# A graph kernel on one core: the second pass's spreads read their weights from PSUM

## The chip, the cores and the metric

One core of a Trainium2 chip runs the kernel. The metric is the device time of one execution in microseconds. Engines are named as in the profile: PE is TensorE, DVE is VectorE, ACT is ScalarE, POOL is GpSimd, SP is SyncE; PEld is TensorE's loading of weights.

## The reference

Four graph layers over 3125 nodes of 128 features and 50000 edges, sorted by destination (dst). Each is a residual: x = x + layer(max(layernorm(x), 0)). Layer 0 is a weighted sum over a node's edges, layer 1 a mean over neighbours with two products, layer 3 a diffusion of nine steps. Layer 2, in which the change lies, runs two stacks of two graph layers and takes the larger result of the two:

```
for i in range(2):
    x1 = _gat_layer(x1, src, dst, W, a_s, a_d, concat=i != 1)
    x2 = _rel_gcn_layer(x2, src, dst, edge_weight, gcn_params[i])
return jnp.maximum(x1, x2)

_gat_layer, for each of 8 heads:
    e = leaky_relu(es[src] + ed[dst], 0.2)
    att = _seg_softmax(e, dst, n)
    out = segment_sum(att[:, None] * Wh[src], dst)
_rel_gcn_layer:
    norm = w / maximum(segment_sum(w, dst)[dst], 1e-16)
    agg = segment_sum(norm[:, None] * h[src], dst); relu(agg)
```

For each edge there are nine weights: eight for the heads' attention and one for the edge weight. The second of the two rounds (i = 1) is the second pass.

## The kernel before

Edges are cut into 392 chunks of 128, one edge a partition, and chunks into 49 batches of 8 (BC). Three edge passes run one after the other: layer 0, the first pass of layer 2 (`layer2_rows`), and the second (`layer2_edges`, lines 2005 to 2430). After them comes the diffusion, in which TensorE is nearly always busy. Each pass gathers the source rows of each chunk with an indirect DMA that GpSimd issues (helper at L234; 392 a pass, tables h_table, value_table, gat_table). In the second pass a row has 264 words: the first table's 128, 8 logits, and another 128. The rows go into a ring of 40 chunks (G); a gather waits until the sums of the chunk 40 before it are done (`e2_mm`).

Because edges are sorted, the destinations of a chunk lie in a window of 16 nodes (WIN), with a 17th column for an edge run shared with the next chunk. For each batch the steps are, engine by engine:

- VectorE: `one_hot` (L2106) marks which window column each edge belongs to; `expand` (L2121), `logits` (L2131, L2133) add the destination's and the gathered source's terms; `scans` (L2141, L2147) and `maxima` (L2155 to L2166) find each segment's maximum; `flags` (L2115).
- ScalarE: `windows_alone` (L2343, L2346) copies the one-hots and puts the shared column in; `turned`, `logits_turned` (L2358), `masks`, `expo` (L2362); `turned_back` (L2368) puts the batch's softmax numerators from PSUM into A; `high_part` (L2374) rounds A to bf16.
- VectorE: `split` (L2185 to L2189) makes the middle and low bf16 parts of A, waiting on `e2_hi`, `e2_rest` and `e2_mid` in turn.
- For each chunk VectorE's `spread` (L2176) multiplies the one-hot (17 columns, bf16, in the arena) by the chunk's nine weights (A, f32, in the arena) into a ring of 7 tiles S of 9 x 17 columns. The arena is the kernel's one large SBUF tensor.
- For each chunk TensorE's `sums` multiplies the gathered rows by the spread (L2292 for the heads, L2293 for the edge weight) and the three parts of the weights by the one-hots (L2295, which waits for `split`), into a PSUM bank; then filler matmuls (L2236) follow. TensorE's `exchange` (L2268 to L2273) waits for the scans of two batches on.
- A PSUM bank takes the sums of three chunks in a row (PER = 3), a group, whose windows overlap by a column. There are four banks in turn (4, 5, 6, 1). ScalarE's `keep_shared` (L2381, L2382) takes the last column of a finished group, VectorE's `share` (L2195, L2196) adds it into the next group's first, and ScalarE's `store` (L2393, L2396) copies each chunk's 16 columns into ACC and SACC at the window's place, seven chunks behind the sums. The first chunk of a group waits until the bank's former group is stored (`e2_sacc`).

The order on each engine is written out by hand: periods p of ten slots q, one batch starting a period; a chunk's spread stands at the slot in `chunk_at`, its sums and stores two slots later (`sums_at`). First spreads of batch b stand at p = b + 3, q = 1, right behind the one-hot of batch b + 3 (q = 0); ScalarE has `windows_alone(b + 3)` at that q = 0, after `turned_back(b)` and `high_part(b)` at q = 9 of the period before. While the pass goes on, the nodes whose sums are complete are taken through their products (`EndNodes`, L2777 to L2867), in the same slots; VectorE's adds of these are at L2818 to L2825.

In the first pass the same kind of spread (L1759) reads its weights from PSUM banks:

```
a8 = weights_back(b)[:, j * H:(j + 1) * H]
e.tensor_tensor(rows, rows, a8.unsqueeze(2).broadcast_to([P, H, K]), ALU.mult).then_inc(e2_spread, 1)
```

Of the kernel before, what the change touches and what calls it, by code (L numbers as in the profile page):

```python
# [8 lines left out]
ALU = mybir.AluOpType  # L9
# [4 lines left out]
P = 128  # L14
# [7 lines left out]
H = 8  # L22
# [114 lines left out]
def build(nc, a, out):  # L137
    ctx = ExitStack()
    with ctx:
# [1372 lines left out]
        e2_windows = sem("e2_windows")  # L1512
        of_windows = [sem(f"e2_windows{k}") for k in range(3)]
        e2_next, e2_masks = sem("e2_next"), sem("e2_masks")
        e2_hi, e2_rest, e2_mid, e2_split = (sem(f"e2_{k}") for k in ("hi", "rest", "mid", "split"))
# [489 lines left out]
        def layer2_edges(begin, nodes):  # L2005
# [39 lines left out]
            NBK = 4  # L2045
            bank_of = lambda c: (4, 5, 6, 1)[c // PER % NBK]
# [49 lines left out]
            def dve(e):  # L2096
# [71 lines left out]
                def spread(c):  # L2168
                    b, j = divmod(c, BC)
                    k4, k3 = b % R4, b % R3  # L2170
                    e.wait_ge(e2_a, nb0 + b + 1)
                    e.wait_ge(e2_less, nb0 + b + 1)
                    e.wait_ge(e2_windows, b + 1)
                    if c >= RS:
                        e.wait_ge(e2_mm, nc0 + c - RS + 1)
                    e.tensor_tensor(S[c % RS], OH[b % RO][:, j, :].unsqueeze(1).broadcast_to([P, H + 1, WIN + 1]),  # L2176
                                    A[k3][:, j, :].unsqueeze(2).broadcast_to([P, H + 1, WIN + 1]), ALU.mult).then_inc(e2_spread, 1)

                def split(b):
                    k3 = b % R3  # L2180
                    hi, mid, lo = (AP[k3][:, :, k, :] for k in range(3))
                    e.wait_ge(e2_hi, b + 1)
                    if b:
                        e.wait_ge(e2_split, b)
                    e.tensor_tensor(RST, A[k3], hi, ALU.subtract).then_inc(e2_rest, 1)  # L2185
                    e.wait_ge(e2_rest, b + 1)
                    e.tensor_copy(mid, RST).then_inc(e2_mid, 1)
                    e.wait_ge(e2_mid, b + 1)
                    e.tensor_tensor(lo, RST, mid, ALU.subtract).then_inc(e2_split, 1)  # L2189
# [128 lines left out]
            def act(e):  # L2318
# [56 lines left out]

                def keep_shared(g):
# [21 lines left out]
                for p in range(NBATCH + 4):  # L2398
                    for q in range(SLOTS):
                        c = sums_at.get(SLOTS * p + q)  # L2400
                        if c is not None:
                            if c % PER == 0 and c:
                                keep_shared(c // PER - 1)
                            if c >= 7:
                                store(c - 7)
# [17 lines left out]
                for c in range(NC - 7, whole):  # L2423
                    store(c)
# [1498 lines left out]
```

## Time and profile before

| | us |
|---|---|
| median of 3 runs | 2413.97 (2410.7 to 2429.18) |
| the profiled execution | 2412.31 |
| its span | 2410.6 |
| PE busy | 2070.1 (86%) |
| VectorE busy | 1441.1 (60%) |
| ScalarE busy | 1306.6 (54%) |
| GpSimd busy | 1181.3 (49%) |

Busy times are sums over all stages; the shares differ from stage to stage, and each stage is read in a view of its own stretch. The second pass begins with its first gather at 1166 us and ends with its last stores at 1722 us. In rows, "idle before" is the time the engine stood still before the instruction, with what ended it.

### The profile page before, as it was taken

To read this page: it belongs to the slowest core of one execution; us is meant where nothing else is said; L and a number is where in the kernel's file an instruction comes from. 1 tells how busy PE (TensorE), PEld (TensorE's weight loads), DVE (VectorE), ACT (ScalarE), POOL (GpSimd) and SP (SyncE) were. 2 spreads that over 40 slices of the span, in tenths; PEclk is the share of its full clock that TensorE was granted. 3 is DMA by queue.
4 is the path that set the end of the run, shared out by engine and by line. 5 is a ranking of instruction groups with operands and counts; after the bars stand their busy time and mean duration, and the time that the engine had idled before them with its cause. 6 is when DMAs were issued, how large, how long until landed. Compare 5 with 4: busy or idle time off the path is not lost.

```text
span 2410.6 us, 46852 instructions
## 1 busy us (share of the span) xinstructions
PE 2070.1 (86%) x11033; PEld 1632.3 (68%) x11098; DVE 1441.1 (60%) x5840; ACT 1306.6 (54%) x5135; POOL 1181.3 (49%) x1244
## 2 busy tenths in 40 slices
PE   2778888887387887778799999998899999999998
PEld 1456665665254454445378888887799999999997
DVE  5677778888376776766356666676533444333443
ACT  3677777776344454544245665666544444434443
POOL 2777777760477777775477777777120000000000
PEclk9996768678677878887899898899999999999999
DMA  3232333336545555554344444444730100000002
GB/s 93 60 91 77 104 102 105 104 113 169 152 123 137 140 139 139 140 140 111 103 108 105 117 114 109 115 117 107 301 103 20 31 28 28 20 16 20 28 28 67
DMA packets 195185, 236.35 MB, mean 98 GB/s; under 512 B 65600, under 2 KB 155198, under 8 KB 194782
## 3 DMA queue, kind: packets, MB, share of 16 engines
q0 software_dynamic: 50176, 131.74, 20.9%
q1 hardware_dynamic: 137924, 98.14, 13.7%
q10 hardware_dynamic: 6810, 3.40, 0.5%
q8 instruction: 100, 1.64, 0.3%
q14 instruction: 175, 1.43, 0.2%
HBM read 186.94 MB, written 46.19 MB: 97 GB/s over the span
## 4 chain that ended last, share of the span: by engine, by line
PE 46%; issue 3%; POOL 3%; DMA 1%; DVE 1%; ACT 1%; SPq 0%; DVEq 0%; ACTq 0%
PE banks L3174 11%; PE banks L3170 11%; PE banks L2236 4%; PE banks L2292 4%; PE banks L3176 4%; POOL arena L234 3%; PE banks L2780 2%; PE banks L2293 2%; PE banks L1876 2%; PE banks L2295 2%; DMA arena<-gat_table,arena 1%; PE banks L3200 1%; PE banks L2258 0%; PE banks L2268 0%; PE banks L2280 0%
## 5 line engine op out<-in xcount | busy, mean ns | idle before, releaser
L3170 PE MATMUL banks<-counts,u_parts 128*128 128x448 f32 x1323 | 488.9, 370 | 3.1 <-DVE u_parts L3307 3.1
L3174 PE MATMUL banks<-counts_even,u_parts 128*128 128x448 f32 x1323 | 485.8, 367 | 0.0
L234 POOL DMA_INDIRECT arena<-value_table,arena x392 | 376.7, 961 | 211.9 <-DMA ed_table<-arena 92.7
L234 POOL DMA_INDIRECT arena<-gat_table,arena x392 | 397.7, 1015 | 159.2 <-issue 90.3
L234 POOL DMA_INDIRECT arena<-h_table,arena x392 | 376.9, 961 | 119.5 <-issue 92.0
L3358 DVE CAST counts_even<-counts 128x448 fp32r<-128x448 bf16 x450 | 163.0, 391 | 317.5 <-PE banks L3174 288.7
L1876 PE MATMUL banks<-arena 128*128 128x265 f32 x784 | 307.1, 505 | 4.8 <-DVE arena L1759 4.1
L3170 PEld LDWEIGHTS banks<-counts,u_parts 128*128 128x128 f32 x1323 | 249.1, 188 | 24.5 <-ACT arena L2797 3.3
L3174 PEld LDWEIGHTS banks<-counts_even,u_parts 128*128 128x128 f32 x1323 | 249.2, 188 | 21.6 <-DVE counts_even L3358 0.3
L889 PEld LDWEIGHTS banks<-arena 128*128 128x128 f32 x784 | 179.6, 260 | 112.7 <-issue 103.0
L3280 ACT ACTIVATE counts_even<-counts 128x896 fp32r<-128x896 bf16 x123 | 117.4, 955 | 207.4 <-PE banks L3174 193.2
L948 ACT ACTIVATE arena<-banks 128x400 f32 x392 | 209.8, 535 | 35.9 <-DVE banks L871 18.1
L889 PE MATMUL banks<-arena 128*128 128x17 f32 x784 | 163.9, 288 | 62.1 <-DMA arena<-h_table,arena 61.1
L886 PE MATMUL banks<-arena 128*128 128x425 bf16 x392 | 177.8, 454 | 31.7 <-DVE arena L847 19.8
L1876 PEld LDWEIGHTS banks<-arena 128*128 128x128 f32 x784 | 153.0, 232 | 65.7 <-DVE arena L1759 33.9
L2236 PE MATMUL banks<-arena 128*128 128x512 bf16 (+1 forms) x540 | 182.8, 396 | 1.9 <-issue 1.0
L2292 PE MATMUL banks<-arena 128*128 128x136 f32 x784 | 178.1, 311 | 2.0 <-issue 1.8
L3283 ACT ACTIVATE counts_even<-counts 128x448 fp32r<-128x448 bf16 x204 | 117.3, 585 | 111.1 <-PE banks L3174 103.5
L2292 PEld LDWEIGHTS banks<-arena 128*128 128x128 f32 x784 | 144.9, 206 | 14.4 <-DVE arena L2176 3.0
L2176 DVE TENSOR_TENSOR arena<-arena 128x153 f32<-128x153 bf16 x392 | 118.4, 307 | 37.8 <-ACT arena L2368 36.3
L940 ACT ACTIVATE arena<-banks 128x26 f32 x392 | 78.9, 201 | 109.1 <-PE banks L889 100.9
L847 DVE TENSOR_SCALAR arena<-arena 128x425 bf16<-128x425 int16 x392 | 136.8, 349 | 0.0
(326 smaller groups left out, 4372.3 us busy)
## 6 DMA issues: line engine op xcount, KB each, us to landing
arena<-ed_table SPq DMA_DIRECT2D x784, 0.5 KB
arena<-turned_rows SPq DMA_DIRECT2D x27, 448.0 KB, 3.4
adj_rows<-arena SPq DMA_DIRECT2D x5, 2400.0 KB
counts<-adj_rows SPq DMA_DIRECT2D x1, 7200.0 KB
sums_rows<-arena SPq DMA_DIRECT2D x49, 132.5 KB
adj_rows<-arena SPq DMA_DIRECT2D x4, 1600.0 KB, 9.0
arena<-h_table,arena POOLq DMA_INDIRECT x392
arena<-value_table,arena POOLq DMA_INDIRECT x392
```

The lines of the kernel that those rows point to most:

```text
L234: return e.indirect_dma_start(into, None, table, bass.IndirectOffsetOnAxis(ap=index.bitcast(U32), axis=0))
L847: e.tensor_scalar(BY_HI_D[:, kx, 0:CC], columns[:, 0:CC], KEY[:, c:c + 1], None, ALU.is_equal).then_inc(l0_onehot, 1)
L886: e.matmul(banks[:, c % RBANK, W1:CS], BY_LO[:, kx, :], BY_HI_D[:, kx, 0:CC], start=True, stop=True, skip_group_check=True)
L889: e.matmul(banks[:, c % RBANK, 0:W1], G[:, k, :], S[:, c // BC % 2, c % BC, :], start=False, stop=True, skip_group_check=True).then_inc(l0 ...
L948: e.activation(first.of(C, j), windows_in(j)[:, 1:, 0:WIN], ACT.Copy, scale=SMALL).then_inc(l0_counted, 1)
L1876: x = e.matmul(total_in(b), OHN[c % RN], G[:, c % RING, :], start=j == 0, stop=j == BC - 1, skip_group_check=True)
L2176: e.tensor_tensor(S[c % RS], OH[b % RO][:, j, :].unsqueeze(1).broadcast_to([P, H + 1, WIN + 1]), A[k3][:, j, :].unsqueeze(2).broadcast_to( ...
L2236: e.matmul(banks[:, 7, 0:n], identb, spare[:, 0:n], start=True, stop=True, skip_group_check=True)
L2292: e.matmul(pv[:, 0:H, :], rows[:, 0:D], S[c % RS][:, 0:H, :], start=begins, stop=True, skip_group_check=True)
L3170: e.matmul(banks[:, 2 * r, 0:HALFW], weight, C_odd[:, w0:w0 + HALFW], start=start, stop=stop)
L3174: x = e.matmul(banks[:, 2 * r + 1, 0:HALFW], weight, tile(n), start=start, stop=stop)
L3358: e.tensor_copy(into, counts).then_inc(d_even_dve, 1)
```

## The change

The spreads no longer read a batch's nine weights from A in the arena. ScalarE copies A once a batch (`weights_copied`) into PSUM bank 1, after the spreads of the batch before are done, and spreads wait for that copy (`e2_near`) and read the bank. The bank is single: it holds one batch. Since bank 1 held sums in turn, three banks of sums are left (4, 5, 6), and stores follow six chunks behind the sums where they followed seven. `split` counts its own steps on VectorE's general semaphore in place of `e2_rest` and `e2_mid`.

```diff
--- before.py
+++ after.py
@@ -1510,9 +1510,10 @@
         e2_ex, e2_m1, e2_m2, e2_less, e2_exp, e2_back, e2_a = (sem(f"e2_{k}") for k in ("ex", "m1", "m2", "less", "exp", "back", "a"))
         e2_spread, e2_mm, e2_kept, e2_shared, e2_acc, e2_sacc = (sem(f"e2_{k}") for k in ("spread", "mm", "kept", "shared", "acc", "sacc"))
         e2_windows = sem("e2_windows")
+        e2_near = sem("e2_near")
         of_windows = [sem(f"e2_windows{k}") for k in range(3)]
         e2_next, e2_masks = sem("e2_next"), sem("e2_masks")
-        e2_hi, e2_rest, e2_mid, e2_split = (sem(f"e2_{k}") for k in ("hi", "rest", "mid", "split"))
+        e2_hi, e2_split = sem("e2_hi"), sem("e2_split")
         SLOTS, AFTER, LEAD, PER = 10, 11, 2, 3
 
         r2_weighed, r2_evicted, r2_stored, r2_scores = (sem(f"r2_{v}") for v in ("weighed", "evicted", "stored", "scores"))
@@ -2042,8 +2043,9 @@
             NGR = -(-NC // PER)
             last_of = lambda g: min(PER * g + PER, NC) - 1
 
-            NBK = 4
-            bank_of = lambda c: (4, 5, 6, 1)[c // PER % NBK]
+            NBK, LAG_OUT = 3, 6
+            weights_near = banks[:, 1, 0:BC * (H + 1)].rearrange("p (c h) -> p c h", h=H + 1)
+            bank_of = lambda c: (4, 5, 6)[c // PER % NBK]
             sums_in = lambda c: banks[:, bank_of(c), 0:PS].rearrange("p (h w) -> p h w", w=HS)[:, :, c % PER * WIN:c % PER * WIN + WIN + 1]
             weights_in = lambda c: banks[0:3 * (H + 1), bank_of(c), PS + c % PER * WIN:PS + c % PER * WIN + WIN + 1]
             nb0, nc0 = NBATCH, NC
@@ -2168,13 +2170,12 @@
                 def spread(c):
                     b, j = divmod(c, BC)
                     k4, k3 = b % R4, b % R3
-                    e.wait_ge(e2_a, nb0 + b + 1)
-                    e.wait_ge(e2_less, nb0 + b + 1)
+                    e.wait_ge(e2_near, b + 1)
                     e.wait_ge(e2_windows, b + 1)
                     if c >= RS:
                         e.wait_ge(e2_mm, nc0 + c - RS + 1)
                     e.tensor_tensor(S[c % RS], OH[b % RO][:, j, :].unsqueeze(1).broadcast_to([P, H + 1, WIN + 1]),
-                                    A[k3][:, j, :].unsqueeze(2).broadcast_to([P, H + 1, WIN + 1]), ALU.mult).then_inc(e2_spread, 1)
+                                    weights_near[:, j, :].unsqueeze(2).broadcast_to([P, H + 1, WIN + 1]), ALU.mult).then_inc(e2_spread, 1)
 
                 def split(b):
                     k3 = b % R3
@@ -2182,10 +2183,10 @@
                     e.wait_ge(e2_hi, b + 1)
                     if b:
                         e.wait_ge(e2_split, b)
-                    e.tensor_tensor(RST, A[k3], hi, ALU.subtract).then_inc(e2_rest, 1)
-                    e.wait_ge(e2_rest, b + 1)
-                    e.tensor_copy(mid, RST).then_inc(e2_mid, 1)
-                    e.wait_ge(e2_mid, b + 1)
+                    rest = dve_own.do(e.tensor_tensor(RST, A[k3], hi, ALU.subtract))
+                    e.wait_ge(dve_own.sem, rest)
+                    middle = dve_own.do(e.tensor_copy(mid, RST))
+                    e.wait_ge(dve_own.sem, middle)
                     e.tensor_tensor(lo, RST, mid, ALU.subtract).then_inc(e2_split, 1)
 
                 def share(g):
@@ -2373,6 +2374,13 @@
                     e.wait_ge(e2_less, nb0 + b + 1)
                     e.activation(AP[k3][:, :, 0, :], A[k3], ACT.Copy).then_inc(e2_hi, 1)
 
+                def weights_copied(b):
+                    if b:
+                        e.wait_ge(e2_spread, nc0 + BC * b)
+                    e.wait_ge(e2_a, nb0 + b + 1)
+                    e.wait_ge(e2_less, nb0 + b + 1)
+                    e.activation(weights_near, A[b % R3], ACT.Copy).then_inc(e2_near, 1)
+
                 def keep_shared(g):
                     c = last_of(g)
                     e.wait_ge(e2_mm, nc0 + c + 1)
@@ -2397,12 +2405,14 @@
 
                 for p in range(NBATCH + 4):
                     for q in range(SLOTS):
+                        if q == 1 and 3 <= p < NBATCH + 3:
+                            weights_copied(p - 3)
                         c = sums_at.get(SLOTS * p + q)
                         if c is not None:
                             if c % PER == 0 and c:
                                 keep_shared(c // PER - 1)
-                            if c >= 7:
-                                store(c - 7)
+                            if c >= LAG_OUT:
+                                store(c - LAG_OUT)
                         if q == 0 and p < NBATCH:
                             windows_alone(p)
                         if q == 2 and p < NBATCH:
@@ -2420,7 +2430,7 @@
                             turned_back(p - 2)
                             high_part(p - 2)
                 whole = PER * (NGR - 1)
-                for c in range(NC - 7, whole):
+                for c in range(NC - LAG_OUT, whole):
                     store(c)
                 keep_shared(NGR - 1)
                 for c in range(whole, NC):
```

## Rows read from the trace of the kernel before

**Rows 1.** Busy time by stretch: PE, PEld, DVE, ACT, POOL, clock, DMA.

```profile
1199.00:1683.00 484.00, 452.06 (x3231) 391.70 (x3287) 310.09 (x1445) 291.92 (x1693) 372.71 (x366) 0.92 0.43 112
```

**Rows 2.** Groups of instructions on POOL: count | busy us, mean ns | idle before.

```profile
L234 POOL DMA_INDIRECT arena<-gat_table,arena x392 | 397.7, 1015 | 159.2 <-issue 90.3 <-DMA ed_table<-arena 40.0 <-PE banks L2295 29.0
L234 POOL DMA_INDIRECT arena<-h_table,arena x392 | 376.9, 961 | 119.5 <-issue 92.0 <-PE banks L889 27.4
L234 POOL DMA_INDIRECT arena<-value_table,arena x392 | 376.7, 961 | 211.9 <-DMA ed_table<-arena 92.7 <-issue 88.4 <-PE banks L1876 28.3
```

**Rows 3.** Line L234: durations min/median/max ns, first and last start.

```profile
L234 POOL DMA_INDIRECT arena<-gat_table,arena x392: 941/949/2832, 1166.1 to 1682.1; - x196
```

**Rows 4.** Timeline of POOL: start, duration us.

```profile
1283.27 2.81 POOL L234 DMA_INDIRECT arena<-gat_table,arena  x1 [0.30 <-issue]
...
1682.07 1.02 POOL L234 DMA_INDIRECT arena<-gat_table,arena  x1 [0.30 <-issue]
```

**Rows 5.** Line L2131: what its engine waited for; its last instruction on the timeline.

```profile
  DMA arena<-gat_table,arena: 58.1, 21
  issue: 20.2, 10
...
1685.83 0.23 DVE L2131 TENSOR_TENSOR arena<-banks,arena 128x64 f32<-128x64 f32 x1 [2.86 <-issue]
```

**Rows 6.** Groups of PE in the stretch 1364 to 1391 us.

```profile
L2295 PE MATMUL banks<-arena 128*27 128x17 bf16 x24 | 4.4, 183 | 0.0
```

**Rows 7.** Timeline of DVE under the gather that starts at 1283.27.

```profile
1283.16 0.67 DVE L2818 TENSOR_TENSOR arena<-arena 128x512 f32<-128x512 f32 x1
1283.75 0.30 DVE L2176 TENSOR_TENSOR arena<-arena 128x153 f32<-128x153 bf16 x1
1283.98 0.27 DVE L2115 TENSOR_TENSOR arena<-arena 64x129 f32<-64x129 f32 x1
1284.18 0.30 DVE L2176 TENSOR_TENSOR arena<-arena 128x153 f32<-128x153 bf16 x1
1284.41 0.41 DVE L2818 TENSOR_TENSOR arena<-arena 128x256 f32<-128x256 f32 x1
1284.75 0.28 DVE L2106 TENSOR_TENSOR arena<-arena 128x128 bf16<-128x128 f32 x1
1284.95 0.30 DVE L2176 TENSOR_TENSOR arena<-arena 128x153 f32<-128x153 bf16 x1
1285.18 0.16 DVE L2195 TENSOR_TENSOR banks<-banks,arena 128x9 f32<-128x9 f32 x1
```

**Rows 8.** Line L1759, the first pass's spread: durations min/median/max.

```profile
L1759 DVE TENSOR_TENSOR arena<-arena,banks x392: 253/274/291, 663.8 to 1147.7; 128x128 f32<-128x128 f32 x196
```

**Rows 9.** Groups of DVE, 1166 to 1730 us.

```profile
L2818 DVE TENSOR_TENSOR arena<-arena 128x512 f32<-128x512 f32 (+1 forms) x46 | 25.1, 545 | 7.7 <-ACT arena L2797 7.6
```

**Rows 10.** Groups of ACT, 1166 to 1730 us.

```profile
L2393 ACT ACTIVATE arena<-banks 128x144 f32 x392 | 112.5, 287 | 24.5 <-issue 14.3 <-ACT arena L2393 2.2 <-DVE banks L2196 1.2
...
L2396 ACT ACTIVATE arena<-banks 27x16 f32 x392 | 62.0, 158 | 0.4
...
L2368 ACT ACTIVATE arena<-banks 128x64 f32<-128x64 f32 x49 | 10.0, 204 | 0.4 <-PE banks L2280 0.4
```

**Rows 11.** Timeline around the first spread of batch 23: DVE, ACT, PE.

```profile
1444.47 0.32 DVE L2176 TENSOR_TENSOR arena<-arena 128x153 f32<-128x153 bf16 x1 [0.42 <-ACT arena L2368]
...
1446.33 0.24 DVE L2189 TENSOR_TENSOR arena<-arena 128x72 bf16<-128x72 f32 x1
...
1448.28 0.35 DVE L2160 SCALAR_TENSOR_TENSOR arena<-arena,banks 64x128 f32<-64x128 f32 x1 [0.90 <-PE banks L2273]
...
1444.97 0.29 ACT L2346 ACTIVATE arena<-arena 128x128 bf16<-128x128 bf16 x1
...
1446.67 0.45 PE L2292 MATMUL banks<-arena 128*128 128x136 f32 x2
...
1447.18 0.18 PE L2295 MATMUL banks<-arena 128*27 128x17 bf16 x1
```

## The prediction

> **What bounds the kernel now.** I began with the busy times by stretch, to see which engines are full in the second pass of layer 2, the only part that the change touches. Between 1199 and 1683 us, TensorE is busy 452 of 484 us, VectorE 310 and ScalarE 292; GpSimd shows 373 [rows 1]. TensorE looks like the bound, but its sum holds filler matmuls, so I read GpSimd next, by the table it gathers from. Each of the three passes issues 392 gathers. In the groups of instructions their mean is 961 ns for two tables and 1015 ns for gat_table, the table of this pass [rows 2]. The idle time ahead of those 392 is 159.2 us, of which 40.0 is one wait for a table before the first. The other 119.2 us are 0.304 us a gather. The two other tables have the same sum, 119.2 and 119.5 us, so I read it as a fixed step of each issue and not as a wait for the ring; 392 x (1.015 + 0.304) = 517 us is then the whole of the stretch from its first gather to the end of its last (1682.07 + 1.02 = 1683.09 [rows 4]). GpSimd is full, though it shows 77% busy.
>
> That this stream sets the pace is seen on VectorE: the step that adds a batch's logits (L2131) waits 58.1 us in 21 places for gathered rows, and 20.2 us in 10 places for something the profile doesn't name, the last of which starts 2.7 us after the end of the last gather, after 2.86 us idle [rows 5]. TensorE by itself goes faster: in the stretch 1364 to 1391 us it did 24 chunks, three batches, in 27 us, 9.0 us a batch [rows 6]; the gathers give one batch in 8 x 1.319 = 10.55 us. So TensorE catches up, runs dry, and waits.
>
> Why is a gather of this pass 54 ns longer? The median is 949 ns and the longest 2832 [rows 3]: few are much longer. The longest kind starts at 1283.27 and takes 2.81 us [rows 4]. The timeline of VectorE beside it shows one unbroken run of instructions that read two arena operands, each started before the one ahead had ended: L2818, spread (L2176), L2115, spread, L2818, L2106, spread, until 1285.25; then comes L2195, whose one operand is in PSUM, and the gather ends at 1286.08, 0.83 us after the last spread [rows 4, 7]. An ordinary gather takes 0.95 us; so, if 0.83 of it come after what it asks for, it asks 0.12 us after its start. I read this as a request that stood behind VectorE's run and got in at the first instruction with one operand in PSUM. Three of the seven links are spreads. In the first pass the spread (L1759) multiplies by weights in PSUM [rows 8], and that pass has gathers of 961 ns.
>
> The Trainium skill (SBUF — State Buffer, Who interferes with whom) says that an instruction of VectorE with two SBUF inputs contends with one of GpSimd that reads SBUF, and not with one that only writes it, and that in its probe tensor_tensor did not stall descriptor generation. By the first half the spread stops holding gathers; by the second it never did, and the change brings nothing there (the third rival). The trace's 2.81 us under a run of tensor_tensors speaks for the first.
>
> **The change, part by part.**
>
> *Spreads read PSUM.* Bound from below: nothing, if the spreads aren't what holds the gathers. From above: every gather at the median, 392 x (1.015 - 0.949) = 26 us. Between them lies the mean of the other passes: 392 x (1.015 - 0.961) = 21 us. That is too much, since this pass has two-operand work that the first lacks: 46 adds of L2818, 25.1 us in sum [rows 9]. A gather that asks within one waits half of it on average: with 23 of 0.67 us and 23 of 0.41 (L2818 in [rows 7]) and a request each 1.3 us, 23 x (0.67 x 0.67 + 0.41 x 0.41) / 2 / 1.3 = 5 us. I take 21 - 5 = 16 us. The same on the long gather: without spreads in the chain the first L2818 ends at 1283.83 and lets it in, 1.4 of 1.86 us earlier. The spread itself: 153 columns in 0.30 us now [rows 7], 128 columns with a PSUM operand in 0.274 [rows 8]; about the same, and VectorE has 174 us idle in the stretch, so nothing.
>
> *The copy into the bank.* ScalarE gets 49 more activations of 72 columns: between 0.204 us (64 columns out of PSUM, L2368 [rows 10]) and 0.29 (128 within the arena, L2346 [rows 11]), say 0.25, the middle, 12 us in sum. ScalarE has 192 us idle in the stretch; the cost isn't its time but its place. The bank holds one batch. The copy waits for the last spread of the batch before, and stands in ScalarE's order behind the window copies L2343 and L2346, which wait for a one-hot (L2106). VectorE makes that one-hot after the last spread of the batch before and just ahead of the first of this one; so the first wait costs nothing, and the place behind the windows does. Take batch 23: its first spread starts at 1444.47, when L2368 released it. L2346 ends at 1445.26; plus 0.25 and a hand-over of 0.04 that is 1445.55, 1.1 us later. Behind the waiting spread on VectorE stand a share, the scans and the split; ScalarE's keep_shared waits for the share, and TensorE for the scans (exchange) and the split. TensorE starts that chunk at 1446.67, and its third matmul, the one that needs the split, at 1447.18. The spread had 1.9 us to spare, the split (ends 1446.57) 0.6: so TensorE is held 0.5 us in this batch. Then VectorE's idle 0.90 us at L2160 takes most of the delay up [rows 11]. Ends: 0 and 1.1 us a batch; I take 0.3 on TensorE.
>
> *Three banks, evictions one chunk earlier.* A group of three chunks now needs the bank of the group three before it. Its last store moves from nine chunks after that group began to eight, and TensorE asks at nine, before at twelve. So slack of three chunks becomes one. The price when it isn't covered is about one pair of stores, 0.287 + 0.158 = 0.445 us [rows 10], for 2.7 groups a batch: 0 to 1.2 us a batch, and I take 0.2, since the store that is one earlier costs no new wait (keep_shared of the same slot already waits for the same share).
>
> *Split with VectorE's own counter.* The same three instructions with as many waits: nothing. GpSimd's and SP's orders aren't touched, and no DMA moves.
>
> **The sum.** TensorE's own pace goes from 9.0 to 9.0 + 0.3 + 0.2 = 9.5 us a batch; the gathers' from 10.55 to (517 - 16) / 49 = 10.2. The gathers stay the bound, and the ends of the handshakes lie in TensorE's and VectorE's waits for them. What is late next is again the last gather, at 1667 in place of 1683. The three batches after it have no cover of that kind: 3 x 0.5 = 1.5 us, less one pair of stores that the earlier eviction takes out of the end: +1 us. Net -15. The profiled execution took 2412.3 us (span 2410.6 and 1.7 around it); the median is 2414.0, 1.7 above. So 2412.3 - 15 = 2397.
>
> **The rivals.**
>
> 1. *All the excess goes.* The runs on VectorE break so often that gathers take their median: -26 + 1 gives 2387. For it: the spread is in most runs. Against: the first pass, with its spreads on PSUM, still has 961.
> 2. *TensorE takes over part.* Both handshakes cost half of their upper ends, 0.55 + 0.6 us: 9.0 + 1.15 = 10.15, which with some of the waits that let its clock fall (0.92 over the stretch [rows 1]) comes to 10.35 or so: 0.2 x 46 = 9 us saved, with the tail 2404. For it: slack of one chunk at the banks is little.
> 3. *The spreads hold no gather*, as the other operations of the run do it, or the request waits for something else: no gain, +1: 2413. Against: a run ends where the PSUM operand comes.
> 4. *Slower: one bank of weights chains VectorE to ScalarE.* Every batch pays the whole 1.1 us and the whole 1.2: 9.0 + 2.3 = 11.3 us a batch. It decides from 10.55 us on; (11.3 - 10.55) x 46 = 35 us, 2447. For it: ScalarE's keep_shared waits on VectorE's share as well, so delays can go round. Against: in batch 23 half of the delay is taken up within the batch.
>
> **How the numbers follow.** Forecast 0.60, all the excess 0.08, part taken over 0.14, no gain 0.10, slower 0.08. A measurement of this kernel tells about 1% from no change, here 24 us: under 2390 is faster, over 2438 slower. Only the first rival is beyond the one and the fourth beyond the other: faster 0.08, same 0.84, slower 0.08. The range goes from the first rival, 2386, to 2411, over the second, which leaves out rivals 3 and 4, 0.18.
>
> **What would show it.** Right: the mean of the gat_table gathers falls from 1015 to about 973 ns and hardly one is over 1.6 us; the last gather ends near 1667; idle time ahead of a gather stays 0.30; L2176 waits about 1 us in nearly every batch, for the new copy; TensorE waits more often, under 1 us, for the split and for ScalarE's stores, and logits still wait for gathers. Wrong: a mean that stays over 1.0 us (rival 3); gathers that wait for TensorE's sums more than 0.3 us, and logits that no longer wait (rivals 2, 4).

## The result, and the profile after

The changed kernel takes 2430.43 us (median of 20 runs, 2414.12 to 2455.1), the kernel before 2417.39 beside it: 1.0048 times as long, 95% interval [1.003, 1.0066]. The forecast was 2397, with a range up to 2411. The profiled execution took 2435.13 us (span 2433.4), 22.8 more than that of before; single executions spread by some 40 us, so the ratios carry the verdicts here and the profiles the reasons. Ratios are of fast runs alone: executions more than 1.5% above the fastest of their kernel are left out, three of the 20 here.

Gathers first. GpSimd's group and the line's durations, changed kernel:

```profile
L234 POOL DMA_INDIRECT arena<-gat_table,arena x392 | 382.1, 975 | 179.7 <-issue 82.7 <-PE banks L2296 60.0 <-DMA ed_table<-arena 37.0
```

```profile
L234 POOL DMA_INDIRECT arena<-gat_table,arena x392: 942/949/1618, 1164.9 to 1688.8; - x196
```

The mean has fallen from 1015 to 975 ns and the longest from 2832 to 1618 [rows 2, 3]: 397.7 - 382.1 = 15.6 us have left the gathers. But the idle time ahead of them, without the one wait for ed_table, is now 179.7 - 37.0 = 142.7 us where it was 119.2: 23.5 us that the fixed step of an issue doesn't explain. The releaser that grew is TensorE's last matmul of a chunk (L2296, once L2295), from 29.0 to 60.0. That matmul is what frees a place of the ring. So GpSimd stands and waits for TensorE, over 0.35 us ahead of 42 gathers. Before, no gap but the one for ed_table was over 0.32 us. The stream is 7.9 us longer, not 16 shorter.

The other side of it is VectorE's logits, which had waited 58.1 us for gathered rows [rows 5] (changed kernel, line L2133):

```profile
L2133 DVE TENSOR_TENSOR arena<-banks,arena x49: 202/226/228, 1176.6 to 1708.0; 128x64 f32<-128x64 f32 x49
its engine sat idle before it (us, times) until:
  PE banks L2253: 17.2, 28
  DMA arena<-gat_table,arena: 13.9, 3
```

They wait for rows in three places only, at the start of the pass. The end of the pass tells the same: the last gather starts at 1688.8, and TensorE's last sum (PE timelines, below: the changed kernel, then the one before) comes 50 us later; before, it came 32 us after the start of the last gather [rows 4]. TensorE is some five batches behind instead of three. The bound has passed from GpSimd to TensorE.

```profile
1738.87 0.18 PE L2296 MATMUL banks<-arena 128*27 128x17 bf16 x1
...
1714.36 0.18 PE L2295 MATMUL banks<-arena 128*27 128x17 bf16 x1
```

What holds TensorE? Waits between 1200 and 1750 us (us in total, times, longest), three lines of the changed kernel and one of the kernel before:

```profile
DVE arena L2177 <- ACT banks L2382: 141.8, 48, 5.4
...
PEld banks L2296 <- DVE arena L2190: 13.6, 25, 1.3
...
PE banks L2296 <- DVE arena L2190: 10.5, 17, 1.2
...
PE banks L2295 <- DVE arena L2189: 1.0, 2, 0.6
```

L2177 is the spread, L2382 the new copy, L2190 the last instruction of the split (L2189 before). The spread waits for the copy in 48 of 49 batches; and TensorE, which waited 1.0 us in two places for the split in the kernel before, waits 10.5 us in 17 places (25 places by its weight loads, the same waits seen from the other queue). A batch at full clock shows the way from the one to the other (timelines of ScalarE, VectorE and TensorE, changed kernel):

```profile
1386.05 0.20 ACT L2369 ACTIVATE arena<-banks 128x64 f32<-128x64 f32 x1
1386.29 0.28 ACT L2375 ACTIVATE arena<-arena 128x72 bf16<-128x72 f32 x1
1386.97 0.30 ACT L2401 ACTIVATE arena<-banks 128x144 f32 x1 [0.41 <-issue]
1387.16 0.16 ACT L2404 ACTIVATE arena<-banks 27x16 f32 x1
1387.22 0.22 ACT L2344 ACTIVATE arena<-arena 128x8 bf16<-128x8 f32 x1
1387.32 0.29 ACT L2347 ACTIVATE arena<-arena 128x128 bf16<-128x128 bf16 x1
1387.52 0.21 ACT L2382 ACTIVATE banks<-arena 128x72 f32<-128x72 f32 x1
...
1387.76 0.32 DVE L2177 TENSOR_TENSOR arena<-arena,banks 128x153 f32<-128x153 bf16 x1 [1.86 <-ACT banks L2382]
...
1389.61 0.24 DVE L2190 TENSOR_TENSOR arena<-arena 128x72 bf16<-128x72 f32 x1
...
1389.05 0.45 PE L2293 MATMUL banks<-arena 128*128 128x136 f32 x2
...
1389.90 0.18 PE L2296 MATMUL banks<-arena 128*27 128x17 bf16 x1 [0.27 <-DVE arena L2190]
```

The weights are complete at 1386.25, when L2369 (`turned_back`) ends. The first spread of the batch starts at 1387.76, 1.5 us later; before, it started 0.03 us later in most batches. The split, behind it on VectorE, ends at 1389.85, and the matmul that needs it starts 0.05 us after. These 0.05 to 0.06 us stand in 30 of the 49 batches, in 3 before: the split releases TensorE batch by batch. In batch 23 of before it had ended 0.6 us earlier than needed [rows 11].

Of the 1.5 us, 0.41 are a gap ahead of a store (L2401) that the profile calls issue. By the order of the program it is where ScalarE loads eight window registers for the stores of the next eight chunks (`first.load(c)` in `store`, when c is a multiple of 8). In the kernel before the same gap (timeline of ScalarE, batch 23) stands behind the window copies, which end at 1445.26:

```profile
1444.64 0.28 ACT L2393 ACTIVATE arena<-banks 128x144 f32 x1
...
1445.74 0.30 ACT L2393 ACTIVATE arena<-banks 128x144 f32 x1 [0.37 <-issue]
```

With the lag of seven chunks the load falls into the second slot of a batch; with the lag of six it falls into the first, ahead of the windows and of the copy. That is a side effect of `LAG_OUT = 6`.

Last, the clock. Stretches of the changed kernel: sum, then PE, PEld, DVE, ACT, POOL busy, granted clock; and the same for L2296 alone (PE and PEld):

```profile
1199.00:1683.00 484.00, 467.81 (x3169) 391.48 (x3168) 296.84 (x1388) 291.48 (x1676) 351.03 (x360) 0.88 0.42 110
...
1343.30:1370.60 27.30, 27.30 (x123) 23.37 (x122) 12.62 (x60) 13.12 (x69) 18.19 (x20) 0.50 0.47 119
...
1371.00:1411.00 40.00, 38.77 (x300) 33.08 (x300) 27.90 (x130) 27.06 (x166) 29.82 (x31) 1.00 0.40 104
```

```profile
1343.30:1370.60 27.30, 2.73 (x14) 1.40 (x14) 0.50 0.47 119
1371.00:1411.00 40.00, 6.08 (x34) 3.01 (x33) 1.00 0.40 104
```

The granted clock of the pass's stretch fell from 0.92 [rows 1] to 0.88. At full clock TensorE does 34 chunks in 40 us, 9.4 us a batch; at half clock (1.2 GHz) 14 in 27.3 us, 15.6 us a batch, with no idle time at all. Four such stretches of 27.3 us begin at 1343.3, 1411.6, 1609.6 and 1677.8; a fifth, of 20.5 us, begins at 1527.7 behind a wait of 0.39 us for a store. Ahead of each of the four stands a wait for the split (PE timeline, changed kernel):

```profile
1341.10 0.18 PE L2296 MATMUL banks<-arena 128*27 128x17 bf16 x1 [1.20 <-DVE arena L2190]
...
1409.26 0.18 PE L2296 MATMUL banks<-arena 128*27 128x17 bf16 x1 [0.82 <-DVE arena L2190]
...
1607.21 0.18 PE L2296 MATMUL banks<-arena 128*27 128x17 bf16 x1 [1.00 <-DVE arena L2190]
...
1675.38 0.18 PE L2296 MATMUL banks<-arena 128*27 128x17 bf16 x1 [0.74 <-DVE arena L2190]
```

In each case the fall follows within 2.5 us. But falls behind waits are not new, nor are they bound to the split. In the kernel before, the fall at 1539.4 follows a wait for the logits; in e5 below, where TensorE never waits for the split, the fall at 1418.6 follows a wait that the profile calls issue (PE timeline and stretch, before, then e5):

```profile
1538.28 0.30 PE L2258 MATMUL banks<-arena 128*64 128x128 f32 x1 [0.74 <-DVE arena L2133]
1539.40:1559.90 20.50, 19.70 (x90) 17.55 (x92) 10.74 (x53) 8.00 (x50) 15.71 (x15) 0.50 0.40 103
...
1417.52 0.24 PE L2281 MATMUL banks<-arena 64*128 64x64 f32 x1 [1.17 <-issue]
1418.60:1439.10 20.50, 19.95 (x89) 17.21 (x90) 9.94 (x48) 8.30 (x53) 15.61 (x17) 0.50 0.47 121
```

### The profile page after: what moved, and what is told of

It is laid out like the page before. It is cut to its first block, busy times and chain, and to the rows that moved or that the text cites. A ratio compares the mean times of both kernels' runs of the same rounds, so it can differ in the third digit from the quotient of the medians.

```text
span 2433.4 us, 46630 instructions
## 1 busy us (share of the span) xinstructions
PE 2104.0 (86%) x11098; PEld 1642.2 (67%) x11098; DVE 1438.5 (59%) x5840; ACT 1319.8 (54%) x5184; POOL 1170.7 (48%) x1244
## 4 chain that ended last, share of the span: by engine, by line
PE 45%; issue 4%; DVE 4%; ACT 3%; POOL 1%; DMA 1%; ACTq 0%; DVEq 0%; SPq 0%
PE banks L3184 11%; PE banks L3180 11%; PE banks L2237 5%; PE banks L3186 4%; PE banks L2293 3%; PE banks L1877 2%; PE banks L2790 2%; PE banks L2294 2%; POOL arena L234 1%; PE banks L2296 1%; PE banks L3210 1%; DVE arena L2177 1%; DVE arena L2143 0%; PE banks L1879 0%; PE banks L2259 0%
## 5 line engine op out<-in xcount | busy, mean ns | idle before, releaser
L234 POOL DMA_INDIRECT arena<-value_table,arena x392 | 378.8, 966 | 210.0 <-DMA ed_table<-arena 90.8
L234 POOL DMA_INDIRECT arena<-gat_table,arena x392 | 382.1, 975 | 179.7 <-issue 82.7
L234 POOL DMA_INDIRECT arena<-h_table,arena x392 | 379.8, 969 | 119.5 <-issue 95.1
L889 PEld LDWEIGHTS banks<-arena 128*128 128x128 f32 x784 | 175.5, 256 | 128.7 <-issue 118.5
L2237 PE MATMUL banks<-arena 128*128 128x512 bf16 (+1 forms) x605 | 217.5, 414 | 0.5 <-DVE arena L2674 0.5
L2177 DVE TENSOR_TENSOR arena<-arena,banks 128x153 f32<-128x153 bf16 x392 | 116.1, 301 | 145.3 <-ACT banks L2382 141.8
L886 PE MATMUL banks<-arena 128*128 128x425 bf16 x392 | 175.6, 448 | 25.7 <-DVE arena L847 15.6
L1877 PEld LDWEIGHTS banks<-arena 128*128 128x128 f32 x784 | 150.4, 229 | 66.6 <-DVE arena L1760 35.7
L2293 PE MATMUL banks<-arena 128*128 128x136 f32 x784 | 187.2, 325 | 2.8 <-ACT arena L2404 2.0
L2293 PEld LDWEIGHTS banks<-arena 128*128 128x128 f32 x784 | 153.6, 219 | 18.9 <-issue 6.1
L2294 PEld LDWEIGHTS banks<-arena 128*128 128x128 f32 x784 | 139.6, 218 | 0.0
```

The costliest lines, as they stand in the source:

```text
L234: return e.indirect_dma_start(into, None, table, bass.IndirectOffsetOnAxis(ap=index.bitcast(U32), axis=0))
L886: e.matmul(banks[:, c % RBANK, W1:CS], BY_LO[:, kx, :], BY_HI_D[:, kx, 0:CC], start=True, stop=True, skip_group_check=True)
L889: e.matmul(banks[:, c % RBANK, 0:W1], G[:, k, :], S[:, c // BC % 2, c % BC, :], start=False, stop=True, skip_group_check=True).then_inc(l0 ...
L1877: x = e.matmul(total_in(b), OHN[c % RN], G[:, c % RING, :], start=j == 0, stop=j == BC - 1, skip_group_check=True)
L2237: e.matmul(banks[:, 7, 0:n], identb, spare[:, 0:n], start=True, stop=True, skip_group_check=True)
L2293: e.matmul(pv[:, 0:H, :], rows[:, 0:D], S[c % RS][:, 0:H, :], start=begins, stop=True, skip_group_check=True)
```

## The experiments

My theory after the first comparison: freed gathers are worth what was forecast, but the hand-over of the weights is so late that the split holds TensorE, which becomes the bound. Rivals: the three banks do the harm; or reading PSUM frees nothing. Each ratio is to the kernel before, timed on the same chip. Edits are shown against the changed kernel.

| kernel | ratio, 95% interval | first spread after `turned_back`, us | gather mean, ns | wait for the ring, us | PE waits for the split, us |
|---|---|---|---|---|---|
| changed, first comparison | 1.0048 [1.003, 1.0066] | 1.5 | 975 | 23.5 | 10.5 |
| e10, changed again | 1.0037 [1.0005, 1.0069] | 1.5 | 971 | 23.4 | 14.7 |
| e1, copy early | 0.9913 [0.9883, 0.9942] | 0.46 | 975 | 4.9 | 0.2 |
| e2, banks alone | 1.0011 [0.9979, 1.0042] | 0.03 | 1014 | 0.7 | 0 |
| e3, copy in arena | 0.9966 [0.994, 0.9993] | 1.0 | 1020 | 8.4 | 7.7 |
| e4, copy before store | 0.9924 [0.9894, 0.9955] | 0.74 | 972 | 4.0 | 2.2 |
| e5, split early | 0.995 [0.9921, 0.998] | 1.5 | 962 | 8.6 | 0 |
| e6, load later | 0.9933 [0.9909, 0.9957] | 1.0 | 976 | 2.3 | 6.6 |
| e7, copy early, in arena | 0.9991 [0.9965, 1.0017] | 0.48 | 1013 | 4.3 | 3.9 |
| e8, copy and split early | 0.9942 [0.9908, 0.9975] | 1.0 | 972 | 6.4 | 0 |
| e9, copy in four | 0.9974 [0.9943, 1.0005] | 1.25 | 970 | 18.3 | 10.3 |
| e11, copy early, load late | 0.9942 [0.9904, 0.998] | 0.46 | 966 | 3.1 | 1.2 |
| e12, lag seven | 1.0619 [1.0565, 1.0672] | 0.97 | 959 | 204.3 | 0 |

The third column is the hand-over, from the end of `turned_back` to the first spread of the batch, the median of 49. The wait for the ring is the idle time ahead of the gathers, less ed_table's, less the fixed 119.2. The waits for the split are those of TensorE's matmuls between 1200 and 1750 us. The last four columns come from one profiled execution each, and those of e1, e3, e9, e11 and e12 took 11 to 29 us longer than the kernel's median. Only e12 is more than 2% from the kernel before; of the others, e2, e7 and e9 have 1 within their intervals.

**e1, the copy right behind `high_part`,** a slot earlier, ahead of the stores and windows.

```
-                        if q == 1 and 3 <= p < NBATCH + 3:
-                            weights_copied(p - 3)
...
                             high_part(p - 2)
+                            weights_copied(p - 2)
```

> The changed kernel with ScalarE's copy moved ahead of the store and of the window copies, right behind high_part. Theory 'place' (the copy stands too late in ScalarE's order, so the first spread and the split of a batch come 1.5 us late, TensorE waits for the split and becomes the bound): the first spread starts about 0.6 us after turned_back and not 1.5, TensorE's wait for the split goes from 24 us (PE and PEld) to under 5, logits wait for gathers again, time some 15 us under the kernel before: 2400, ratio 0.993. Theory 'banks' (three banks with one chunk of slack hold TensorE): no better than the changed kernel, ratio 1.005. Theory 'clock' (the half-clock stretches come by themselves): ratio 1.00 to 1.005 with as many low stretches as the changed kernel.

Faster than both kernels: 0.9913. The gathers keep their 975 ns, the waits for the split go but for 0.2 us, and GpSimd hardly waits for the ring (groups of GpSimd, this run):

```profile
L234 POOL DMA_INDIRECT arena<-gat_table,arena x392 | 382.1, 975 | 162.5 <-issue 89.1 <-DMA ed_table<-arena 38.4 <-PE banks L2296 35.1
```

**e2, three banks and the lag of six alone:** spreads read the arena as before, no copy.

```
-                    e.wait_ge(e2_near, b + 1)
+                    e.wait_ge(e2_a, nb0 + b + 1)
+                    e.wait_ge(e2_less, nb0 + b + 1)
...
-                                    weights_near[:, j, :].unsqueeze(2).broadcast_to([P, H + 1, WIN + 1]), ALU.mult).then_inc(e2_spread, 1)
+                                    A[k3][:, j, :].unsqueeze(2).broadcast_to([P, H + 1, WIN + 1]), ALU.mult).then_inc(e2_spread, 1)
...
-                        if q == 1 and 3 <= p < NBATCH + 3:
-                            weights_copied(p - 3)
```

> Three banks and six chunks of lag alone: spreads read the arena as before and wait as before, no copy. Theory 'place': near the kernel before, ratio 1.000 to 1.003, the gat_table gathers at 1015 ns again. Theory 'banks': as slow as the changed kernel, ratio 1.005 or more. Theory 'clock': ratio about 1.00.

No change that can be told, 1.0011. The interval leaves room for 0.4%; but e1, with the same three banks, is faster than before, so the banks by themselves don't do the harm (their waits here are 5.1 us in 6 places). The gathers stay at 1014 ns.

**e3, the copy at its place, into the arena,** with four banks and the lag of seven: the hand-over without PSUM.

```
-            NBK, LAG_OUT = 3, 6
-            weights_near = banks[:, 1, 0:BC * (H + 1)].rearrange("p (c h) -> p c h", h=H + 1)
-            bank_of = lambda c: (4, 5, 6)[c // PER % NBK]
+            NBK, LAG_OUT = 4, 7
+            weights_near = at(tn_at + STEPS + 2 + 258, [BC, H + 1])
+            bank_of = lambda c: (4, 5, 6, 1)[c // PER % NBK]
```

> The hand-over alone: four banks and seven chunks of lag as before, the copy at the changed kernel's place but into a tile of the arena, so spreads wait for it and read the arena. Gathers stay at about 1015 ns under every theory. Theory 'place': TensorE waits for the split; the copy comes 1.0 us after turned_back and not 1.5, since the load of the windows' registers stays behind it; ratio 1.003 to 1.010. Theory 'banks': ratio 1.000.

I expected a loss and got 0.9966. The hand-over is the 1.0 us that I expected; what I had wrong is its price. TensorE waits 7.7 us for the split here, and yet nothing is lost. It was this miss that turned me to the register load, the half microsecond between 1.0 and 1.5. Why it is 0.3% faster than before I can't say; its interval ends just below 1.

**e4, windows and copy ahead of the slot's stores.**

```
-                        if q == 1 and 3 <= p < NBATCH + 3:
+                        if q == 0 and p < NBATCH:
+                            windows_alone(p)
+                        if q == 0 and 3 <= p < NBATCH + 3:
                             weights_copied(p - 3)
                         c = sums_at.get(SLOTS * p + q)
...
-                        if q == 0 and p < NBATCH:
-                            windows_alone(p)
```

> The changed kernel with the window copies and the copy ahead of the store (and its register load) of the same slot. Theory 'place': the first spread starts about 0.9 us after turned_back in place of 1.5; between the changed kernel and e1, ratio 0.997 to 1.000. Theory 'banks': as the changed kernel, 1.005. Theory 'clock': 1.005.

Better than expected, 0.9924 with 0.74 us: the copy stays behind the windows, and only stores and load have changed places with it.

**e5, the split ahead of the first spread,** the copy left late.

```
+                        if q == 0 and 3 <= p < NBATCH + 3:
+                            split(p - 3)
...
-                        if q == 2 and 3 <= p < NBATCH + 3:
-                            split(p - 3)
```

> The changed kernel with VectorE's split of a batch moved ahead of its first spread, into the time in which VectorE waits for the copy; the copy stays where it was. Theory 'split' (TensorE is held at the third matmul of a batch's first chunk, by the split behind the late spread): TensorE's wait for the split goes from 24 us to under 3 though VectorE still waits some 1.5 us after turned_back, ratio 0.993 to 0.997. Theory 'spread' (the late first spread itself holds TensorE): the wait moves to the first matmul of the chunk, ratio 1.002 or more.

This is the run that tells most. The first spread is as late as ever, 1.5 us, but the split no longer stands behind it, and some 1% of time is gone against the changed kernel. The line of L2296 in this run has an empty list where the changed kernel has 24.1 us in 42 places:

```profile
L2296 PE MATMUL banks<-arena x392: 182/183/196, 1195.7 to 1701.1; 128*27 128x17 bf16 x196
its engine sat idle before it (us, times) until:
who waited for it (us, times):
```

So the harm goes through the split; a late spread by itself does little. Not all of the 1% need be the waits: the gathers are 13 ns shorter than in the changed kernel, 5 us in sum, while the wait for the ring is 15 us shorter.

**e6, the registers loaded behind the copy,** in two sets.

```
-                first = Windows(e, FI, "e2")
+                loaded = [Windows(e, FI, f"e2_{k}") for k in range(2)]
...
                             weights_copied(p - 3)
+                            loaded[(p - 3) % 2].load(BC * (p - 3))
...
-                    if c % BC == 0:
-                        first.load(c)
+                    first = loaded[c // BC % 2]
```

> The changed kernel with the load of a batch's eight window registers taken out from between turned_back and the copy (two sets of registers, loaded right behind the copy). If the load is what made the hand-over 1.5 us and not the 1.1 of the prediction: the first spread starts 1.0 to 1.1 us after turned_back, and by the two points 0.74 us (ratio 0.992) and 1.5 us (1.005) the ratio is 0.996 to 0.998. If the load costs nothing: 1.5 us and 1.005 again.

Better than expected: 0.9933. Nothing else is moved: the copy still stands behind stores and windows, and the hand-over is down to 1.0 us. GpSimd's row (groups, this run) and the stretch of the pass:

```profile
L234 POOL DMA_INDIRECT arena<-gat_table,arena x392 | 382.8, 976 | 158.4 <-issue 87.1 <-DMA ed_table<-arena 36.9 <-PE banks L2296 34.4
```

```profile
1199.00:1699.00 500.00, 472.12 (x3430) 410.10 (x3491) 324.11 (x1519) 320.35 (x1846) 353.16 (x362) 0.94 0.44 120
```

158.4 - 36.9 = 121.5 us, 2.3 over the fixed sum: gathers are the bound again, and the clock is 0.94. TensorE still waits 6.6 us for the split in 13 places, and the split still releases it in 22 batches of 49. So 6.6 us of such waits cost nothing that shows here.

**e7, e1's early copy, into the arena** (four banks, lag of seven): e1 without PSUM. The edits are those of e1 and e3 together.

> Four banks, seven chunks of lag, the copy at the early place of e1 but into a tile of the arena, so that spreads read the arena: e1 without PSUM. Gathers at 1015 ns. If e1's gain comes from the freed gathers: ratio 0.997 to 1.001. If it comes from something else in the hand-over: about 0.992 as e1.

0.9991, and the gathers are back at 1013 ns (groups of GpSimd, this run):

```profile
L234 POOL DMA_INDIRECT arena<-gat_table,arena x392 | 396.9, 1013 | 159.3 <-issue 91.9 <-DMA ed_table<-arena 35.8 <-PE banks L2296 31.5
```

So what e1 wins, it wins because the spreads read PSUM.

**e8, copy and split early** (e1 and e5 together).

> e1 with the split ahead of the first spread as well. Theory 'split': TensorE's waits for the split go, but they were few in e1; the split's 0.75 us now delays the first spread by about 0.5 us, which its lead covers; ratio 0.988 to 0.992, at or a little under e1. Theory 'spread': 0.993 to 0.997, worse than e1.

0.9942 lies in the range of the theory 'spread', 0.993 to 0.997, with an interval that reaches into the other's, so the run doesn't part the two; nor can it be told from e1 alone. No gain from a second cure is seen.

**e9, the copy in four pieces,** on top of e6: a delay without a register load.

```
-                    e.activation(weights_near, A[b % R3], ACT.Copy).then_inc(e2_near, 1)
+                    for i in range(0, BC, 2):
+                        piece = e.activation(weights_near[:, i:i + 2, :], A[b % R3][:, i:i + 2, :], ACT.Copy)
+                    piece.then_inc(e2_near, 1)
```

> The kernel with the register load behind the copy (ratio 0.993), and the copy cut into four activations of 18 columns, whose last one releases the spreads. By the nearest rows (stores of 0.16 us, copies of 0.21) four of them take 0.65 to 0.8 us in place of 0.21, so that the first spread of a batch starts about 1.5 us after turned_back again, as in the changed kernel, now with no register load between. Theory (the delay of the first spread does the harm, whatever makes it): ratio 1.002 to 1.006, TensorE waits for the split in some 25 to 45 batches for 20 to 30 us in sum. Rival (the register load does the harm by itself, by late evictions or by ScalarE's sequencer): ratio 0.992 to 0.996, as without the cut.

Between the two: 0.9974. My pieces were too cheap for a clean test. Four of them take 0.49 us together (timeline of ScalarE, this run), so that the hand-over is 1.25 us, and not the 1.5 that I wanted:

```profile
1390.91 0.49 ACT L2383 ACTIVATE banks<-arena 128x18 f32<-128x18 f32 x4
```

Even so TensorE waits for the split 10.3 us in 19 places and GpSimd 18.3 us for the ring. A delay without a load brings the waits back, and part of the time. This profiled execution took 2427 us, where the kernel's median is 2410.

**e10, the changed kernel again,** with no edit, beside e9, e11 and e12.

> The changed kernel itself, unedited, beside the others on one chip. Expected: ratio 1.003 to 1.007 as before, 1.5 us from turned_back to the first spread, waits for the split of 20 to 28 us. If it comes out under 0.999, the differences between the experiments were differences between chips, and the theory of the register load falls.

1.0037, with waits of the same kind. The first ratio holds in a second comparison, and e11, timed beside it on the same chip, is 0.95% lower. So the differences are not between chips, as far as this pair shows; e1 to e8 had no changed kernel beside them.

**e11, both cures** (e1's place, e6's registers).

> The changed kernel with both cures that helped alone: the copy right behind high_part (0.991) and the register load of the stores away from the start of the slot (0.993). Theory (gathers are the bound again once the first spread is under 1 us late, so that a second cure has nothing left to give): ratio 0.990 to 0.994, gathers of 970 to 978 ns. Rival (TensorE is still the bound, and each cure gives a part): 0.984 to 0.988.

0.9942, as e8: no better than one cure, and well short of the rival's 0.984 to 0.988.

**e12, three banks with the lag of seven.**

```
-            NBK, LAG_OUT = 3, 6
+            NBK, LAG_OUT = 3, 7
```

> The changed kernel with the evictions seven chunks behind, as in the kernel before, and still three banks. The register load of the stores then stands behind the window copies again. Theory: the first spread of a batch comes 1.0 to 1.1 us after turned_back in place of 1.5; but a bank comes free only in the slot in which TensorE asks for it, so that TensorE waits for stores, 0 to 0.45 us for each of 131 groups. Ratio 0.993 to 1.000: below the changed kernel's 1.005, if the load was the harm. Rival (the lag of six is harmless and the wait for the bank is what counts): 1.005 or more.

Far off what I expected: 6.2% slower. The hand-over is 0.97 us and the split holds nothing, as the theory has it, but a bank now comes free in the very slot in which TensorE asks for it. The rival, that the wait for the bank counts, has it. Waits (1200 to 1750 us) and the stretch of the pass, this run:

```profile
PE banks L2293 <- ACT arena L2404: 25.9, 27, 1.8
```

```profile
1199.00:1915.00 716.00, 641.22 (x3453) 540.32 (x3514) 328.30 (x1530) 320.13 (x1852) 350.36 (x365) 0.68 0.31 85
```

Waits of about 1 us (in the whole pass 43 of them, 36.9 us), and the granted clock of the whole pass is 0.68. The pass ends 200 us later than in before in this execution, and the ratio is worth 150 us, though the gathers are the shortest of all. So the lag of six is not a choice beside the three banks; it is what makes them possible, and the register load comes with it unless it is moved.

## Why the prediction was wrong, step by step

*What bounds the kernel before: right.* The gathers do. Where they alone get faster and nothing else gets in the way, the time falls (e1, e4, e6).

*Spreads read PSUM, -16 us: right.* 15.6 us in the changed kernel; the forecast mean was 973 ns (16 us over 392 gathers are 974), measured 975. That it agrees so closely is luck: the ten profiles with spreads on PSUM show 959 to 976. e1 and e7 differ in where the copy lies (with the banks that this leaves, which e2 shows to leave the gathers alone, 1014 ns), and show 975 against 1013 ns, 0.9913 against 0.9991. The Trainium skill (SBUF — State Buffer, Who interferes with whom) has two VectorE inputs in SBUF contend with a GpSimd instruction that reads SBUF: e7 against e1 agrees. That tensor_tensor leaves descriptor generation alone, as its probe had it, is not what these gathers show: 38 ns each, 15 us in sum, hang on the place of one operand of a tensor_tensor. The third rival falls with it.

*Three banks, 0.2 us a batch: right in size as built, wrong in its bound.* e2 shows no cost that can be told. But I priced an uncovered bank at 0.445 us a group, 1.2 us a batch at most. e12 has it uncovered and loses 150 us, 3 us a batch, while its clock is 0.68; the price had left the clock out. An estimate from the rows: 2 x 0.32 x 716 = 458 us at half clock, 386 more than the 72 of before, each losing 1 - 9.4 / 15.6 = 0.4 of itself, are 154 of the 200 us that this pass is longer; the waits themselves are 37.

*The copy, first spread 1.1 us later: mis-sized.* Without the register load ahead of it, it is 1.0 (e6), with it 1.5. I read ScalarE's order around batch 23 in the rows of before, where the load stands behind the windows, and didn't ask what the lag of six does to an `if c % BC == 0` inside `store`. On TensorE I took 0.3 us a batch; the waits for the split are 10.5 / 49 = 0.2 us a batch, and the pace that I forecast for TensorE, 9.5 us a batch, is 9.4 in a stretch at full clock. So the size was right where I had looked, and wrong for the rest, as the next step tells.

*"The gathers stay the bound": this step failed.* It set 9.5 against 10.2 us a batch. But 9.0, the number it grew from, is the pace of a stretch at full clock [rows 6], and the gathers' pace is a mean over everything. At half clock a batch takes 15.6 us. The pass of before had a granted clock of 0.93 on the mean, as the first of the two rows below has it (the second is the changed kernel's), so that 2 x 0.07 = 0.14 of it lay at half clock. With that share 9.5 us becomes 1 / (0.14 / 15.6 + 0.86 / 9.5) = 10.05: hardly a margin to 10.2. In the changed kernel, at 0.87, the share is 0.26, which gives 1 / (0.26 / 15.6 + 0.74 / 9.4) = 10.5, over 10.2. TensorE is the bound, the ring fills, GpSimd waits. TensorE's idle time in these rows says the same: 515 - 481 = 34 us before, 540 - 523 = 17 in the changed kernel. The pass's own mean, with the slow first batches, is 540 / 49 = 11.0.

```profile
1199.00:1714.00 515.00, 481.24 (x3449) 417.66 (x3509) 327.81 (x1530) 311.29 (x1803) 372.80 (x366) 0.93 0.44 118
```

```profile
1199.00:1739.00 540.00, 523.05 (x3517) 439.08 (x3516) 326.02 (x1530) 324.31 (x1855) 356.30 (x365) 0.87 0.41 112
```

*The rivals.* The fourth, one bank of weights that chains VectorE to ScalarE, comes nearest: its place is right, though it charged the whole of both handshakes and named no clock (2447 against 2430). I gave it 0.08; its argument against, that batch 23 takes half of the delay up, goes with what e6 shows at 1.0 us, and not with the changed kernel's 1.5. The second rival did name TensorE with its clock, but at 10.35 us a batch it stayed under the gathers' 10.55 and came out at 2404, a gain. What the forecast said would prove it wrong is what the trace shows: gathers that wait for TensorE's sums and logits that no longer wait.

*What is shown and what isn't.* Shown: the harm goes through the split's place behind the first spread (e5), and it disappears when the load moves and nothing else (e6). Moving a delay of another kind in brings part of it back (e9). Not settled: how much of the last 0.6% between e9 and the changed kernel beside it (e10) is 0.25 us more of delay and how much the load itself, since their intervals just touch; and which waits make the clock fall. All four stretches of 27.3 us at half clock follow a wait for the split, but 17 such waits were seen, and most were not followed by a fall; and in before and in e5 falls follow other waits. The size matters: by the two rows above, 2 x 0.13 x 540 = 140 us lay at half clock in the changed kernel and 72 before, and 68 us more, losing 0.4 each, are 27 us (an estimate), as much as the 25 us by which the stretch is longer, where the waits for the split are 10.5. Each comparison's runs also spread by their clock (the changed kernel's mean granted clock in e10's runs 0.885, before 0.888 beside it; e6 0.895, before 0.887 beside it), which goes the same way as the times, though these means hold the stages before the pass too. Half clock is thus part of the price of a TensorE without slack, perhaps the larger part, argued from these means and the rows, and not set by an experiment of its own.

## What to carry to other kernels

Two paces may be compared only if both are means over the same stretch: a pace from a piece at full clock beats every rival on paper, and the clock takes the margin back. When a constant in a schedule moves, follow everything that hangs on it, register loads under a modulo too, and see what is queued behind. And a change that frees one engine and delays a second can be right in its purpose: e1, e4, e6, e8 and e11, each with a few lines moved, all beat both kernels, the one before by 0.6 to 0.9%.

## What the hardware showed that I had not expected

ScalarE's load of eight window registers shows as idle time in which the engine waits for nothing that the profile names, ahead of the next activation in its order: a median of 0.41 us in the changed kernel, 0.27 before and 0.21 in e6, where it stands behind the copy. What stands behind is late by it: moving it took the hand-over from 1.5 to 1.0 us (e6). With 43 waits of TensorE for a bank, of 0.9 us on the mean, the granted clock was 0.68 over 716 us (e12), though it was busy 641 of them; and a fall after one wait of 0.74 us left it at half clock for 27.3 us in which it was never idle. Which waits make the clock fall, no run here shows. Cutting one copy of 0.21 us into four made it 0.49 us, not four times as long.
